# Attention programs of three engines written out with constants in place of loops over chunks and pairs of heads

## The diff under test

The programs of TensorE, ScalarE and VectorE in attention no longer go through `over_pairs` but through a Python loop that writes each of the 52 pairs of steps out. Chunk, pair and step are then plain numbers: every address and every value waited for is a constant. The work, its order on each engine and its semaphores are the same. GpSimd and SyncE keep their loops.

```diff
+        def written_out(pair_of_steps):
+
+            for c in range(CHUNKS):
+                for pair in range(PAIRS):
+                    last = c == CHUNKS - 1
+                    nxt = c % 2 if pair < PAIRS - 1 else None if last else 1 - c % 2
+                    pair_of_steps(c * H + pair * 2, c, pair, c % 2, nxt, last)
+
...
         @block.vector
...
-            over_pairs(v, pair_of_steps)
+            written_out(pair_of_steps)
...
         @block.scalar
...
-            over_pairs(a, pair_of_steps)
+            written_out(pair_of_steps)
...
         @block.tensor
...
             pe.wait_ge(piece_done, 2 * H)
-            over_pairs(pe, pair_of_steps)
+            written_out(pair_of_steps)
```

## The computation

```python
def _L0_gnn_ref(node_matrix, adjacency_matrix, Wks, Wqs, Wvs, Wo):
    adj = jnp.maximum(adjacency_matrix, jnp.eye(n))
    keys = jnp.einsum('nj,hjk->hnk', node_matrix, Wks)
    queries = jnp.einsum('nj,hjk->hnk', node_matrix, Wqs)
    values = jnp.einsum('nj,hjk->hnk', node_matrix, Wvs)
    atts = jnp.einsum('hqk,hmk->hqm', queries, keys) / key_dim ** 0.5
    atts = atts - 1e+16 * (1.0 - adj)[None, :, :]
    atts = jax.nn.softmax(atts, axis=-1)
    return jnp.einsum('hqm,hmk,hko->qo', atts, values, Wo)
x = x + _L0_gnn_ref(_layernorm(x, axis=-1), adj, Wks, Wqs, Wvs, Wo)
x = x + _L0_ffn_ref(_layernorm(x, axis=-1)[None], ...)[0]   # gate, top 2 of 8 experts
```

## The kernel as it stood

| | before |
|---|---|
| median of 3 runs | 2500.82 us |
| the profiled execution | 2497.34 us, span 2495.3 us |
| busy share PE / weight load / DVE / ACT / POOL | 87% / 70% / 79% / 71% / 20% |
| matmuls for scores (L712, L713; L714 likewise), each | 274 ns from start to end, x2704 of L712 and of L713 |
| matmuls for the ring (L691), each | 372 ns, x1456 |
| DVE row maximum on the ring (L542), each | 671 ns + 141 ns for reading the result, x1456 |
| DVE low half (L555), each | 1031 ns, x728 |
| fused register operations of TensorE's weight-load queue at L691, 300 to 1700 us | x646, median 46 ns |
| instruction queues | q8 107 packets, 1.75 MB; q14 76 packets, 0.62 MB |
| first and last reciprocal of a step (L560) | 213.3 us, 2040.0 us |

### Profiler output for the unedited kernel

The page is one execution under the profiler, slowest core; times in us unless marked ns, Lnnn a source line. Parts: engine busy times, 40 slices in busy tenths (PEclk is TensorE's granted clock), DMA queues, the critical chain, the costliest instruction groups (busy, mean ns, idle before and its releaser), DMA issues. The chain is left out here.

```text
span 2495.3 us, 76967 instructions
## 1 busy us (share of the span) xinstructions
PE 2162.6 (87%) x23837; PEld 1750.0 (70%) x23838; DVE 1983.7 (79%) x4548; ACT 1775.2 (71%) x2572; POOL 510.8 (20%) x510
## 2 busy tenths in 40 slices
PE   4959999999999999999999999999999976526993
PEld 2627777777777777777777777777777754415883
DVE  4638998899898898889998999888988957673445
ACT  2448888788887888888887888888888763312541
POOL 2001111111111111111111111111111118404772
PEclk9979999999999999999999999999999988757997
DMA  5762223222322232223332333223222125414666
GB/s 143 172 185 69 85 74 90 79 82 74 94 77 76 82 93 78 75 82 91 80 86 72 82 89 86 73 76 93 81 76 65 34 87 198 129 42 85 149 148 211
DMA packets 190039, 239.88 MB, mean 96 GB/s; under 512 B 78752, under 2 KB 146080, under 8 KB 189600
## 3 DMA queue, kind: packets, MB, share of 16 engines
q1 hardware_dynamic: 177488, 207.87, 31.2%
q0 software_dynamic: 8832, 26.22, 3.4%
q10 hardware_dynamic: 3536, 3.41, 0.4%
HBM read 141.09 MB, written 29.49 MB: 68 GB/s over the span
## 5 line engine op out<-in xcount | busy, mean ns | idle before, releaser
L641 ACT ACTIVATE prob<-scores 128x768 f32<-128x768 f32 (+1 forms) x832 | 725.6, 872 | 162.3 <-PE scores L714 140.1
L555 DVE TENSOR_TENSOR prob_hl<-prob,prob_hl 128x768 f16<-128x768 f32 (+1 forms) x728 | 750.7, 1031 | 9.3 <-ACT prob_hl L643 9.2
L712 PE MATMUL scores<-Q,K 128*128 (+1 forms) x2704 | 741.5, 274 | 14.0 <-issue 3.1
L713 PE MATMUL scores<-Q,K 128*128 128x256 f16 x2704 | 739.9, 274 | 0.0
L643 ACT ACTIVATE prob_hl<-scores 128x768 f16<-128x768 f32 (+1 forms) x832 | 727.5, 874 | 1.7 <-PE outp L730 1.7
L542 DVE CUSTOM_DVE_ANT_0 ring<-ring,mask 128x512 f32<-128x512 f32 (+1 forms) x784 | 498.6, 671 | 134.4 <-PE ring L691 125.9
L728 PE MATMUL outp<-V,prob_hl 128*128 (+1 forms) x5408 | 587.7, 222 | 2.5 <-DVE prob_hl L555 2.1
L691 PE MATMUL ring<-K,Q 128*128 (+2 forms) x1456 | 492.2, 372 | 92.5 <-DVE blockmax L542 45.8
L730 PE MATMUL outp<-V,prob_hl 128*128 (+1 forms) x5408 | 565.8, 194 | 0.0
L728 PEld LDWEIGHTS outp<-V,prob_hl 128*128 128x128 f16 x5408 | 493.6, 98 | 14.2 <-DVE prob_hl L555 3.0
L730 PEld LDWEIGHTS outp<-V,prob_hl 128*128 128x128 f16 x5408 | 484.6, 99 | 20.4
(11 more groups left out here) (181 smaller groups left out, 1954.3 us busy)
## 6 DMA issues: line engine op xcount, KB each, us to landing
K<-K SPq DMA_DIRECT2D x104, 416.0 KB, 3.9
stage<-in_adj SPq DMA_DIRECT2D x97, 416.0 KB, 3.3
stage<-in_adj_t SPq DMA_DIRECT2D x97, 416.0 KB, 4.1
stage<-in_we POOLq DMA_DIRECT2D x16, 512.0 KB, 5.1
q_dram<-qk SPq DMA_DIRECT2D x52, 128.0 KB, 2.4
K<-qk SPq DMA_DIRECT2D x52, 128.0 KB, 2.4
Q<-q_dram SPq DMA_DIRECT2D x104, 64.0 KB, 3.3
att_dram<-att SPq DMA_DIRECT2D x52, 128.0 KB, 2.2
```

The source lines that it names most:

```text
L555: v.tensor_tensor(prob_hl[:, g % 2, LO, 0:cols], prob[:, g % 2, 0:cols], prob_hl[:, g % 2, HI, 0:cols], ALU.subtract).then_inc(lo_done, 1)
L641: a.activation(prob[:, g % 2, 0:cols], scores[:, g % 2, 0:cols], ACT.Exp)
L712: pe.matmul(o, K[:, h, t * P:(t + 1) * P], Q[:, parity, h, :], start=True, stop=False)
L713: pe.matmul(o, K2[:, u, t * P:(t + 1) * P], Q2[:, u, :], start=False, stop=False)
```

## Timing with the edit

Change in run time: -2.7%.

The changed kernel took 2433.48 us (median of 4 runs, 2433.01 to 2435.85) against 2500.47 us before (4 runs, 2496.85 to 2504.42): ratio 0.9734, 95% interval 0.9717 to 0.9751, 67 us less. The profiled execution took 2433.68 us with a span of 2431.9 us, so 63.4 us less than the span before. All of it lies in attention (to about 1 us): from the first to the last reciprocal of a step (one per step, L560 before and L568 after) 1826.7 us became 1762.2, 64.5 us less.

The account below looks back on a forecast made before the run. The prediction took TensorE to bound attention, busy 382.5 of 400 us. From 2501 us it took 32 us for the jumps and 35 us for register arithmetic, giving 2434 us, likely between 2385 and 2480.

Parts of the forecast that it names:

- the jumps: Attention's loop over two chunks: removing its backward jump, taken five times, saves 17.4 + 5 x 3 = 32 us.
- the register arithmetic: Between TensorE's instructions, counted at the pairs of ring matmuls: removing it saves 35 us.
- the clock: After each long jump the granted clock is 0.57 over 4 us; estimated loss 3 us per jump, five times.
- idle time: At the five long jumps TensorE waits only for issue, 3.9 us at the longest, 17.4 us in all.
- the excess of the ring matmuls over their bare columns: A ring pair holds TensorE 0.62 us against 0.43 needed; 0.19 us, 7 pairs per step, 104 steps: 138 us at most.
- a quarter: Share of the 138 us at the ring counted as saved, 35 us; part is waiting for VectorE, part semaphore latency.
- the step that was too narrow: In attention, what shortens a step on TensorE counts in full until VectorE, which frees the ring, ends last.
- The strongest way to the other side: Fetching does not keep ahead: each of 26 pairs no longer repeating cached code stalls 6.5 us, 2603 us; slower had chance 0.12.
- The bytes of TensorE's instruction queue: With every pair fetched anew, the instruction queue's 1.75 MB should grow to about 3 MB, beside 82 GB/s of data.

## Looking back

### Why the prediction was right, and where its steps were off

The kernel got faster by 67 us, from 2500.5 to 2433.5 us, by two causes of about equal size. TensorE, ScalarE and VectorE no longer jump back over two chunks (35 us: with only the chunks written out the kernel took 2461.65 us), and addresses and waits are constants in place of register arithmetic on TensorE (29 us: with no jump but the numbers still in registers it took 2462.50 us). Both were named: 32 us were forecast for the jumps and 35 us for the register arithmetic, 2434 us in all. That the sum came out within 1 us is partly luck: the clock was counted 6 us too high and some 8 us beyond it were not foreseen.

**The long jumps: 35 us, forecast 32.** The loop over two chunks jumps back five times. At each TensorE had nothing to issue; the row of its queue at that loop in the trace of the kernel before shows the branch itself (durations ns min/median/max, times of the first and last; the sixth is not taken, 79 ns):

```profile
L427 PEldq COMPARE_BRANCH  x6: 79/3548/3973, 474.6 to 1903.7; - x6
```

against the branch of the short loop over pairs, 29 of them between 300 and 1700 us:

```profile
L423 PEldq COMPARE_BRANCH  x29: 76/218/236, 369.6 to 1693.9; - x29
```

Five long jumps made gaps of 3.3 to 4.1 us from start to start, 18.4 us in all, as forecast (17.4 us of idle time). After each the granted clock was 0.5 of full, the lower of its two levels (1.2 instead of 2.4 GHz), 23.9 us in five stretches. Here the forecast was too high: it counted 3 us per jump, 15 us, and against the same matmuls of the kernel after, those in the slow stretches took 9 us longer, 1.8 per jump. With the chunks written out and the loop over pairs kept, gaps and slow stretches vanished and the kernel took 0.9861 of its time before, 35 us less. So gaps and clock explain 27 of the 35 us; the other 8 to 10, which the forecast did not have, lie in small amounts at the ring, at the turning matmuls and elsewhere. Fewer register operations alone do not explain them: the kernel without jumps and with 8,472 of TensorE's 8,541 register operations gained the same 35 us. Their cause stays open.

```profile
q8 instruction: 1, 0.02, 2.3%
```

The Trainium skill, Runtime: NRT & Kernel Launch, section Instruction fetch mechanics, says that prefetch is sequential and that a taken branch whose target is outside the window held on chip waits for its page. The trace agrees: the jump over two chunks costs 3.3 to 4.0 us at TensorE, the one over a pair 0.22 us.

**Constants in place of registers: 29 to 32 us, forecast 35.** With no jump at all but the numbers still in registers the kernel took 2462.50 us, 29 us more than with constants (32 by the two ratios to the kernel before). The forecast took the excess of the ring matmuls over their bare columns, at most 138 us, and counted a quarter, as part of it is VectorE's and the semaphore's. The ceiling was right by luck: it came from one pair, times seven pairs per step, while a step has six pairs and two single blocks. Summed over the trace, outside the slow stretches and the 14 blocks with which attention begins, the excess was 138 us before and 113 after. The judgement held that most of it would stay; the quarter itself was a guess. From the last ring matmul to the first score matmul 33 us were saved, around the two turning matmuls 7, which the forecast did not have, and 8 to 11 were given back where TensorE, quicker now, waits for VectorE to free the ring (from the first to the second ring matmul 230.9 us became 241.5). Register work was felt only there, where the queue of TensorE was short after a wait: of 357 us of such work some 30 counted.

**Whose work it was: the step that was too narrow.** The forecast spoke of TensorE alone. With TensorE alone written out the kernel took 0.9857 of before, 36 us less, and with ScalarE and VectorE alone 0.9948, 13 us less. Written out together they give 67, some 17 more than the sum; in the profiled executions attention got 35.5, 16.8 and 64.4 us shorter, so 12 more than the sum. The reason is the long jump: all three engines make it at nearly the same time, and one that still makes it holds the others. Gaps and slow clock cost 27 us before; 22 of them stayed with TensorE alone written out, 25 with ScalarE and VectorE alone, and none with all three. With TensorE straight, VectorE's own jump (2.8 us without instructions) freed the ring late and TensorE waited some 2.8 us, five times, with the slow clock after it. And the register operations of the other engines had a share in the ring's pace: with only ScalarE and VectorE in constants the distances from the first to the second ring matmul got 10 us shorter in sum, though TensorE kept its registers. That it was VectorE's part is argued from the place, where TensorE waits for VectorE, and was not tried apart.

**The strongest way to the other side did not come.** It was that fetching straight code would not keep ahead and each pair would stall, 2603 us. The bytes of TensorE's instruction queue grew from 1.75 to 2.77 MB (forecast about 3), and no gap above 2.5 us is left in attention. The kernel with registers and no jumps fetched 3.29 MB and took 2462.50 us; the one with short jumps fetched 1.59 MB and took 2461.65. Beside 84 to 85 GB/s of data that difference cost nothing that shows.

What stays open: which of TensorE's register operations at the ring mattered (those ahead of the wait for the ring or those ahead of the first score) was not tried apart; nor was VectorE's share told from ScalarE's; nor is the cause known of the 8 to 10 us that the jumps' removal gave beyond gaps and clock.

### What to carry to other kernels

Look for an engine that waits for "issue" at a fixed period: here a period of two chunks gave away a jump back that waited for its code, and writing out the outer loop alone, with a short inner loop left, already won the 35 us with no more code fetched than before (1.59 against 1.75 MB for TensorE). Register arithmetic costs only where the engine's queue runs dry, so add up the distances between matmul starts at the waits instead of the time of the register operations (30 us of 357 here). And write out all engines that are coupled by a short ring together: TensorE left alone with the long jump kept 25 of the 27 us that the jump cost, and ScalarE and VectorE left with it kept 22.

### What was not expected

- The row of a branch means different things on different queues. On TensorE's the wait is inside it (218 ns at the short loop, 3.5 us at the long jump, medians before; 0.08 us where it isn't taken). On ScalarE's and VectorE's it reads 45 and 56 ns at both loops, and the wait lies behind it: after the long jump their next queue instruction starts 2.5 to 3.0 us later, after the short one 0.1 to 0.3 us.
- A gap of some 2.8 us at the ring was enough for five stretches of 3.4 us at half clock. After the gaps of 3.3 to 4.1 us of the kernel before, three stretches were 3.4 and two 6.8 us long; after gaps of 3.4 to 3.8 us with ScalarE and VectorE alone written out all five were 3.4.
- Twice TensorE's instruction bytes in a straight line (3.29 against 1.59 MB) made no difference in time.
